# A carried state for the second half of a causal two-pass attention, with its outputs split over two PSUM banks

## The edit

For the second tile's tokens, the full block of W2 is no longer made. Per unit, a state es(first tile).T @ v(first tile) of 64 x 128 for each head is made on TensorE right behind the slot scores, copied to SBUF by ScalarE, and read by one matmul for each head right behind the token weights. The masked weights have two blocks instead of three. The outputs of the two heads stand in two banks (2 and 7), the output projection in bank 6. On ScalarE the copy of k's halves (`swap_k`) moves behind the gate and the values of the next unit; on VectorE the mean square moves into the next step and the accumulation to the end of the step.

```diff
-        ps_vg, ps_o = ps[:, 2:4, :], ps[:, 2, :]
+        ps_vg = ps[:, 2:4, :]
+        ps_state = ps[:, 4, 384:512]
...
         def y_bank(u):
-            return 4 if u == LAST else 7
+            return {LAST - 1: 7, LAST: 4}.get(u, 6)
+        def o_bank(u, h):
+            return 2 if h == 0 else 6 if u == LAST else 7
+        def out_tile(u, h, tt):
+            return ps[:, o_bank(u, h), tt * P:(tt + 1) * P]
...
                 def slot_scores(u):
                     after(pe, ve_qet, u)
+                    after(pe, ve_acc, u - 1)
...
+                def carried_state(u):
+                    b = u % B
+                    after(pe, ac_state, u)
+                    pe.wait_ge(ac_val, TT * u + 1)
+                    for h in range(2):
+                        m = slice(h * M, (h + 1) * M)
+                        mm = pe.matmul(ps_state[m, :], es[:, b % 2, m], val[:, b % 2, 0, h * DK:(h + 1) * DK], start=True, stop=True)
+                    mm.then_inc(pe_state, 1)
...
                 def token_weights(u):
                     pe.wait_ge(ve_qet, u + 1)
+                    pe.wait_ge(ac_state, u + 1)
...
-                        pe.matmul(ps_aw[:, h, 0:T], e[:, 0:P], qeT[m, 0:T], start=True, stop=True)
+                        pe.matmul(ps_aw[:, h, 0:P], e[:, 0:P], qeT[m, 0:P], start=True, stop=True)
...
+                def carried_outputs(u):
                     if u < LAST:
                         pe.wait_ge(ac_val, TT * (u + 1) + 1)
                         pe.wait_ge(ac_th, TT * (u + 1) + 1)
                         pe.wait_ge(ve_gate, TT * (u + 1) + 1)
+                        after(pe, ac_ogh, u)
+                        after(pe, ve_ogl, u)
+                    else:
+                        pe.wait_ge(ve_og, LAST)
+                    for h in range(2):
+                        m = slice(h * M, (h + 1) * M)
+                        pe.matmul(out_tile(u, h, 1), qeT[m, P:T], state[m, :], start=True, stop=False)
...
                 def outputs(u):
-                        pe.matmul(ps_o[:, h * P:(h + 1) * P], wt[:, h, 0:P], v[:, 0, :], start=True, stop=True)
-                        pe.matmul(ps_o[:, (2 + h) * P:(3 + h) * P], wt[:, h, P:T], v[:, 0, :], start=True, stop=False)
-                        mm = pe.matmul(ps_o[:, (2 + h) * P:(3 + h) * P], wt[:, h, T:T + P], v[:, 1, :], start=False, stop=True)
+                        pe.matmul(out_tile(u, h, 1), wt[:, h, P:T], v[:, 1, :], start=False, stop=True)
+                        mm = pe.matmul(out_tile(u, h, 0), wt[:, h, 0:P], v[:, 0, :], start=True, stop=True)
...
# TensorE's step
                     slot_scores(u)
+                    carried_state(u)
                     project_k(u + 1)
...
                     token_weights(u)
+                    carried_outputs(u)
                     if u > 0:
                         project_out(u - 1)
...
# ScalarE
+                def copy_state(u):
+                    act.wait_ge(pe_state, u + 1)
+                    after(act, pe_o, u)
+                    copy(state[:, :], ps_state).then_inc(ac_state, 1)
...
                 def square(u):
-                    act.activation(sq[:, :, 0:DK], ps_o.rearrange("p (a d) -> p a d", a=4), ACT.Square).then_inc(ac_sq, 1)
+                    for h in range(2):
+                        ins = act.activation(sq[:, h::2, 0:DK], ps[:, o_bank(u, h), 0:T].rearrange("p (a d) -> p a d", a=TT), ACT.Square)
+                    ins.then_inc(ac_sq, 1)
...
                         values(u, 1)
+                    copy_state(u)
...
                         outputs_turned(u - 1)
-                    swap_k(u + 1)
                     gate_tanh(u + 1, 0)
                     values(u + 1, 0)
+                    swap_k(u + 1)
                     exp_slots(u + 1)
...
# VectorE
-                        ve.tensor_tensor(wt[:, h, :], ps_aw[:, h, 0:3 * P], mask3, ALU.mult).then_inc(ve_wt, 1)
+                        ve.tensor_tensor(wt[:, h, :].rearrange("p (c t) -> p c t", c=2), diag(ps_aw[:, h, :]), tri2, ALU.mult).then_inc(ve_wt, 1)
...
                     causal_scores(u)
+                    if u > 0:
+                        mean_square(u - 1)
...
-                    if u > 1:
-                        accumulate(u - 2)
...
                     inverse_sums(u + 1)
-                    mean_square(u)
+                    if u > 0:
+                        accumulate(u - 1)
+                    if u == LAST - 1:
+                        mean_square(u)
```

More of the change, by code:

```diff
@@ L81, in decoder_layer @@
         tri = con[:, C_TRI:C_TRI + P]
-        mask3 = con[:, C_TRI:C_TRI + 3 * P]
         ident = con[:, C_ID:C_ID + P]
-        ones = con[:, C_TRI + P:C_TRI + 2 * P]
         acc = sb("acc", [P, B * TT, D])
@@ L111, in decoder_layer @@
         at = sb("at", [P, 2, 384])
-        wt = sb("wt", [P, 2, 384])
+        wt = sb("wt", [P, 2, 2 * P])
+        state = sb("state", [P, DK])
         okT = sb("okT", [P, T])
@@ L176, in decoder_layer @@
         s1_cp, s1_last = sem("s1_cp"), sem("s1_last")
[L177 to L180, removed]
+        pe_q, pe_k, pe_s, pe_vg, pe_a, pe_p, pe_okt, pe_qet, pe_w2, pe_o, pe_ogt, pe_wo, pe_state = (
+            sem("pe_" + n) for n in ("q", "k", "s", "vg", "a", "p", "okt", "qet", "w2", "o", "ogt", "wo", "state"))
+        ac_swq, ac_swk, ac_at, ac_ogh, ac_es, ac_exp, ac_val, ac_th, ac_sq, ac_zq, ac_state = (
+            sem("ac_" + n) for n in ("swq", "swk", "at", "ogh", "es", "exp", "val", "th", "sq", "zq", "state"))
         ve_ss, ve_at, ve_og, ve_qcos, ve_kcos, ve_ok, ve_mx, ve_qet, ve_ogl, ve_cum, ve_sc = (
@@ L365, in token_weights @@
                         e = es[m, b % 2, T:2 * T]
-                        pe.matmul(ps_aw[:, h, 0:T], e[:, 0:P], qeT[m, 0:T], start=True, stop=True)
+                        pe.matmul(ps_aw[:, h, 0:P], e[:, 0:P], qeT[m, 0:P], start=True, stop=True)
                         pe.matmul(ps_aw[:, h, T:T + P], e[:, P:T], qeT[m, P:T], start=True, stop=True).then_inc(pe_w2, 1)
-                def outputs(u):
-                    b = u % B
-                    pe.wait_ge(ac_val, TT * (u + 1))
+                def carried_outputs(u):
                     if u < LAST:
@@ L375, in outputs @@
                         pe.wait_ge(ve_gate, TT * (u + 1) + 1)
+                        after(pe, ac_ogh, u)
[5 more added lines that the diff above has]
+                        pe.matmul(out_tile(u, h, 1), qeT[m, P:T], state[m, :], start=True, stop=False)
+                def outputs(u):
+                    b = u % B
+                    pe.wait_ge(ac_val, TT * (u + 1))
                     for h in range(2):
@@ L386, in turn_outputs @@
                     pe.wait_ge(ve_og, u + 1)
-                    after(pe, ve_acc, u)
+                    if u == LAST:
+                        pe.wait_ge(ve_acc, LAST)
                     for g in range(4):
@@ L444, in memory_scores @@
                         pe.wait_ge(ac_swk, UNITS)
+                        pe.wait_ge(ve_cum, UNITS)
                     if b > 0:
@@ L542, in last_step @@
                     slot_scores(LAST)
+                    carried_state(LAST)
                     turn_outputs(LAST - 1)
@@ L548, in last_step @@
                     token_weights(LAST)
+                    carried_outputs(LAST)
                     turn_memory(0, [0])
@@ L800, in last_step @@
                     values(LAST, 1)
+                    copy_state(LAST)
                     outputs_turned(LAST - 1)
@@ L876, in cumulate @@
                     e = es[:, n % 2, T:2 * T]
-                    unread = e if n == 0 else ps_ok
+                    unread = e if n == 0 else ps_k[:, 0:T]
                     ve.tensor_tensor_scan(cum[:, :], e, unread, 0.0, ALU.add, ALU.bypass).then_inc(ve_cum, 1)
@@ L922, in gated @@
                         ins = ve.scalar_tensor_tensor(
-                            out=og[:, g, :], in0=ps_o[:, g * P:(g + 1) * P], scalar=rstd[:, g:g + 1],
+                            out=og[:, g, :], in0=out_tile(u, g % 2, g // 2), scalar=rstd[:, g:g + 1],
                             in1=gate[:, b % 2, g // 2, (g % 2) * DK:(g % 2 + 1) * DK], op0=ALU.mult, op1=ALU.mult)
@@ L1149, in step @@
                     inverse_sums(u + 1)
-                    mean_square(u)
+                    if u > 0:
+                        accumulate(u - 1)
+                    if u == LAST - 1:
+                        mean_square(u)
                 def last_step():
                     causal_scores(LAST)
-                    accumulate(LAST - 2)
                     gated(LAST - 1)
```

## What the kernel has to compute

```
z   = cumlogsumexp(s, axis=tokens)          # s: [head, T, M], M = 64 slots
es, enz = exp(s), exp(-z)
A   = where(tril, q @ k.T * scale, 0)
ok  = enz * (A @ es)                        # [T, M]
qv  = softmax(ok, axis=-1)
W2  = where(tril, (qv * enz) @ es.T, 0)     # [T, T], T = 256
o   = W2 @ v                                # [T, 128]
o_g = rms_norm(o) * g_norm_weight * silu(hs @ Wg.T)
out = o_g @ Wo.T
```

## The kernel as it stood

| | before |
|---|---|
| time, median (lowest to highest) | 527.63 us (527.12 to 527.88) |
| profiled execution: its time, its span | 527.01 us, 525.2 us |
| TensorE busy | 506.0 us (96%) |
| VectorE busy | 425.9 us (81%) |
| ScalarE busy | 307.8 us (59%) |
| GpSimd busy | 268.5 us (51%) |
| chain that ended last, TensorE's share | 89% |
| all waits of TensorE for others, from 60 to 440 us | 0.5, 0.2 and 0.2 us |

### One profiled run, no edit

One profiled execution on the slowest core, in us unless ns is written; L12 is line 12 of the kernel. 1 busy time (PEld: TensorE's weight loads), 2 busy tenths in 40 slices (PEclk: granted clock), 3 DMA queues, 4 the chain that ended last, 5 costly groups with the idle time before them and its releaser, 6 DMA issues.

```text
span 525.2 us, 10737 instructions
## 1 busy us (share of the span) xinstructions
PE 506.0 (96%) x3602; PEld 442.8 (84%) x3602; DVE 425.9 (81%) x876; ACT 307.8 (59%) x845; POOL 268.5 (51%) x216
## 2 busy tenths in 40 slices
PE   4789999999999999999999999999999999999996
PEld 4678888888888888888888888888888876889895
DVE  3878888898988888888888888888888888767675
ACT  4455756565657565756565666565656564536533
POOL 2455755575548454845484548454845474112011
PEclk9899999999999999999999999999999999999998
DMA  8183020002000200020002000200000020000001
GB/s 293 63 344 162 1 86 2 21 1 86 2 20 1 87 0 21 2 87 1 20 2 86 8 16 7 79 21 3 2 0 2 1 81 1 1 1 22 21 1 40
DMA packets 5733, 22.31 MB, mean 42 GB/s; under 512 B 560, under 2 KB 1840, under 8 KB 4144
## 3 DMA queue, kind: packets, MB, share of 16 engines
q1 hardware_dynamic: 5680, 21.64, 11.5%
HBM read 20.59 MB, written 1.05 MB: 41 GB/s over the span
## 4 chain that ended last, share of the span: by engine, by line
PE 89%; DVE 3%; issue 1%; ACT 1%; POOL 1%; POOLq 0%; DVEq 0%; ACTq 0%
PE ps L278 52%; PE ps L333 5%; PE ps L366 4%; PE ps L343 3%; PE ps L389 3%; PE ps L380 3%; PE ps L381 3%; PE ps L382 3%; PE ps L334 2%; PE ps L450 2%; PE ps L473 2%; PE ps L357 1%; PE ps L367 1%; PE ps L351 1%; PE ps L345 1%
## 5 line engine op out<-in xcount | busy, mean ns | idle before, releaser
L1232 POOL TENSOR_TENSOR rot<-rot,con 128x512 f32<-128x512 f32 x64 | 82.0, 1280 | 73.3 <-ACT rot L593 70.7
L593 ACT ACTIVATE rot<-ps 64x512 f32<-64x512 f32 x128 | 75.9, 593 | 47.1 <-DVE rot L852 45.6
L278 PE MATMUL ps<-xh,wh 128*128 128x256 f32 x256 | 78.8, 308 | 6.6 <-DVE wl L940 6.6
L278 PE MATMUL ps<-xl,wh 128*128 128x256 f32 x256 | 73.0, 285 | 0.0
L278 PE MATMUL ps<-xh,wl 128*128 128x256 f32 x256 | 72.9, 285 | 0.0
L1253 POOL TENSOR_TENSOR rstd<-ss,con 128x4 f32<-128x4 f32 x32 | 32.6, 1018 | 76.9 <-DVE ss L914 76.9
L644 ACT ACTIVATE sq<-ps 128x512 f32<-128x512 f32 x32 | 19.1, 597 | 77.1 <-PE ps L382 77.1
L278 PEld LDWEIGHTS ps<-xh,wh 128*128 128x128 f32 x256 | 49.5, 193 | 11.9 <-DVE xl L965 6.6
L883 DVE RECIPROCAL enzT<-cum 128x256 f32<-128x256 f32 x32 | 56.1, 1753 | 1.1
L278 PE MATMUL ps<-wh,xh 128*128 128x512 f32 x128 | 55.6, 434 | 0.0
L278 PE MATMUL ps<-wh,xl 128*128 128x512 f32 x128 | 50.6, 395 | 0.0
(11 more groups left out here) (142 smaller groups left out, 1464.3 us busy)
## 6 DMA issues: line engine op xcount, KB each, us to landing
wraw<-w_pairs SPq DMA_DIRECT2D x7, 1088.0 KB, 5.1
woraw<-wo_pairs SPq DMA_DIRECT2D x8, 256.0 KB, 2.5
ctxf<-ctx_feat SPq DMA_DIRECT2D x1, 2048.0 KB, 7.6
ctxt<-ctx_tok SPq DMA_DIRECT2D x1, 2048.0 KB, 12.2
acc<-x_tok SPq DMA_DIRECT2D x1, 1024.0 KB, 8.9
w1raw<-w SPq DMA_DIRECT2D x1, 1024.0 KB, 14.1
rot<-w SPq DMA_DIRECT2D x1, 1024.0 KB, 4.8
ctxf<-x_feat SPq DMA_DIRECT2D x1, 768.0 KB, 7.2
```

What stands on the lines that cost most here:

```text
L278: mm = pe.matmul(o, a, b, start=first and n == 0, stop=last and n == len(ops) - 1)
L593: return act.activation(o, i, ACT.Copy)
L1232: po.tensor_tensor(heads(dst[:, :]), heads(src[:, :]), sin2, ALU.mult).then_inc(done, 1)
```

## On the chip

About level: a run takes 0.32% more time than it did.

The changed kernel takes 528.81 us (median; 527.77 to 529.49) against 527.08 us (526.07 to 527.88) for the kernel before in the same comparison: a ratio of 1.0032, 95% interval 1.0025 to 1.0038. It is slower by 0.3%, where 521.5 us had been forecast. The profiled execution has a span of 526.5 us against 525.2 us.

What follows compares the result with a forecast made beforehand. TensorE, busy 96% of the span, was taken as the bound; -0.45, -0.22 and +0.47 us net -0.2 us a step, over 31 steps about -6 us, giving 521.5 us, range 518.5 to 526.5 us.

Steps and rivals of the forecast that it cites:

- -0.45 us for two output matmuls of a step: TensorE, output projection: two of the six output matmuls, 0.22 us each, go from every step.
- -0.22 us for the token weights: TensorE, token weights: 128 columns fewer for each head, counted as one 128-column matmul since the heads run side by side.
- +0.47 us for the two new pairs of half-array matmuls: TensorE: two added pairs of 128 columns, counted at 0.22 to 0.25 us each behind a stretch already split in halves.
- about 0.2 us is left, so this should just hold: k's rotation on GpSimd before the scores on TensorE: slack remaining after the copy's move, added state and earlier scores.
- the 1.16 us by which k's rotation ended before the scores: GpSimd to TensorE in the kernel before: rotation ended at 203.65, taken as the slack k could spend.
- 0.55 us for the new place of the copy: ScalarE: moving k's copy behind the gate and the values delays k by 0.55 us (200.89 to 201.44).
- the narrow place: k's rotation on GpSimd ahead of the scores: about 0.2 us left, said to cap any larger gain.
- way to the other side: TensorE: small matmuls not overlapping, carried outputs waiting for the gate, or late k, 0.3 to 0.4 us a step; about 532 us.
- The rival in the prediction: Carried outputs wait for the gate in bank 2, one of several causes of a slower kernel; slower given chance 0.10.

## Afterwards

### Why the prediction was wrong

**The main cause.** In the changed kernel TensorE waits in nearly every step for the rotated k. That wait costs 0.15 us in most steps and 0.17 us on the mean, and a second stop, before the first projection with the next pair's weights, costs 0.27 us in every fourth step; together they eat the 0.2 us a step that the change saves, and a step takes 13.05 us, where it took 13.02 us before. With only the wait for k taken away, by halving one GpSimd multiplication of k's rotation (one head of k keeps an old product), the changed kernel took 523.14 us instead of 528.81; with GpSimd's order also changed so that the next pair's weights are ready in time, 522.02 us. The same halved multiplication in the kernel before made no difference (526.71 us against 526.77 us).

**The sum of TensorE's work was right, term by term.** The prediction counted -0.45 us for two output matmuls of a step, -0.22 us for the token weights, and +0.47 us for the two new pairs of half-array matmuls (a pair is one matmul for each head): -0.2 us. Without the stops the trace shows -0.45 us for the outputs. The first pair of the token weights went from 0.54 us to the next start (201.09 to 201.63) to 0.32 us (202.60 to 202.92): -0.22 us. The carried outputs take 0.33 us and the carried state 0.32 us, but the pair ahead of each of them lost 0.09 to 0.10 us: before, there were 0.32 us between the last slot score, or the last token weight, and the next full-array matmul; after, a pair of the same form follows by 0.22 to 0.23 us, and the longer pitch stands behind that pair instead. So the two new pairs cost 0.46 us. In all a step goes from 13.02 to 12.79 us. The Trainium skill, "TensorEngine Tiling (Array Packing)", section Tiling Modes, Key Properties, says that a change of the tiling mode drains TensorE while different tiles work independently; this trace agrees in so far as about 0.1 us stands once at the end of each half-array stretch and did not double when a second pair of the same form was put behind the first.

**The step that failed is "about 0.2 us is left, so this should just hold".** The prediction took the 1.16 us by which k's rotation ended before the scores and subtracted 0.55 us for the new place of the copy, 0.22 us for the carried state and 0.2 us for the earlier scores. Two things were wrong in it.

- The handover was left out. When the scores do wait, they start 0.14 to 0.15 us (0.18 us once) behind the end of the rotation on GpSimd. The slack to spend was about 1.0 us, not 1.16 us.
- The delay was read from the wrong follower. The 0.55 us is the pitch from the gate to the slot exponentials, which followed the values before. In the changed kernel the copy of k follows the values, and gate and values take 0.68 us (201.16 to 201.84).

With both, 1.16 - 0.15 - 0.68 - 0.22 - 0.2 is -0.09 us: the scores come a little too early for k, and a stop of 0.08 us is what the usual steps show. The stop then costs once more: the first score matmul after it takes 0.51 us to the next start instead of 0.43 us, and 0.43 us again with the wait taken away; why is not shown. So 0.08 us late cost 0.15 us a step. The 1.16 us were also those of a usual step: ahead of the fourth unit's scores of most pairs the kernel before had 0.97 us, and there, in the third step of a pair, the wait cost 0.23 us.

**A missed bound: a loop through four engines.** In one step the scores lead, over the slot scores, to the maximum on VectorE, the exponentials, the first copy of the turned outputs, the gate, the values and the copy of k on ScalarE, k's rotation on GpSimd, and the next scores. The change lengthened it at two places, the carried state (0.22 us) and the gate and values before the copy (0.68 us). With its handover and the longer first score matmul this loop takes 12.94 us, the step that the trace shows, where TensorE's own stream needs 12.79 us. The prediction saw the narrow place and said that it caps a larger gain. Its way to the other side, with a chance of 0.10, named a late k among other causes, at 0.3 to 0.4 us a step and 532 us; k did come late, by a tenth of a microsecond, which the sum had passed as room to spare.

**The mean square's new place was not priced.** The prediction gave VectorE and GpSimd no cost for it. In the fourth step of a pair the inverse root now starts later, and the low part of the next pair's weights behind it; TensorE stands still for 0.27 us before the first projection with these weights. Making the weights first, with k early already, took that away and 1.1 us of the time with it (523.14 to 522.02 us; their intervals against the kernel before, 0.9912 to 0.9942 and 0.9892 to 0.9922, overlap, but the step in the trace falls from 13.05 to 12.86 us).

**The bank that forced the order.** The rival in the prediction had the carried outputs wait for the gate in bank 2. In the changed kernel, where the copy of k stands behind the gate, the list of waits has only one stop of 0.2 us there. With the copy put back in front, the kernel took 543.76 us: the carried outputs then started 0.21 us behind the gate's end and most steps took 13.53 us. So neither of the two orders is free. Bank 2 is wanted 1.5 us earlier in the step than before, and either the gate is late for it or k is late for the scores.

**What is left.** Between the first and the last scores the changed kernel without both stops (GpSimd's multiplication halved and the next pair's weights made first) is 6.1 us shorter than the kernel before, but its time is only about 4.8 us under it (522.02 against 526.77 us). Behind the last unit's scores the changed kernel and its three variants (the two without stops and the one with the copy of k put back) take 98.44 to 98.46 us, against 97.97 us before. There the list of waits of the changed kernel has 0.2 us more at the turned outputs and 0.6 us at the turned x of the second batch row, where TensorE did not wait before, and 0.2 us less at the outputs. That turned x already starts 16.24 us behind the last scores instead of 15.73 us, so all of the 0.5 us falls ahead of it. The stretch before the first scores differs by 0.4 us between two executions of kernels that have the same operations there, so it is taken for scatter. What sets the 0.5 us at the end was not tried and stays open.

### What to carry to other kernels

Before counting a saving on the busiest engine, follow the longest loop that leaves it and comes back in one step, and price the loop with its handovers (here 0.14 to 0.15 us from GpSimd to TensorE) and with the pitch of the operations in their new neighbourhood: here 0.2 us seemed left, and these two terms alone took 0.28 us. Where a change writes a shared bank earlier, the operation that must move out of the way moves another one back: ask which chain that one is in. To find stops on a stream of pipelined matmuls, compare start-to-start times at every change of stage, since a stop that the modelled end of the matmul before covers, as in most steps here, is in no list of waits.

### What the runs showed that was not expected

- The list of waits named 0.2 us of waiting for k in 380 us, while taking away that wait made the kernel 5.7 us faster. The Trainium skill, "Perfetto Trace Analysis", section Identifying Performance Opportunities, Optimization Strategy, advises looking for gaps between the slices of the engine in question; here the gaps are covered by the modelled ends, 205.66 + 0.39 us over a next start at 205.96, and only the pitch of the starts (0.30 us instead of 0.22 us) shows them.
- A stop of 0.08 us cost another 0.07 us in the matmul behind it (0.51 us to the next start instead of 0.43 us).
- Pairs of half-array matmuls of 128 columns, one for each head, took 0.22 to 0.23 us to the next start inside a stretch of the same form and 0.32 to 0.33 us at its end. The two pairs put at the ends of such stretches so cost 0.46 us a step (0.32 + 0.33, less the 0.10 and 0.09 that the pairs ahead of them lost), against 0.67 us that went from the outputs and the token weights (0.45 + 0.22): a small but real profit.
